# Six dense pairs of a graph layer moved from the second gather's stage to the final scatter's stage

## The diff under test

`NM`, the number of pairs dealt to the second gather's stage, goes from 25 to 19. With it `LATE` goes from 74 to 68: six more pairs run beside the final scatter, which then has 30. `on_vector` also follows `LATE`: a pair from `LATE` on has two of its eight groups of rows normalized on VectorE, one of the second gather's stage has all eight on ScalarE. So pairs 68 to 73 now have the form of the final stage.

```diff
 NA = 14
 NS = 35
-NM = 25
+NM = 19
 VROWS = 2
```

## The computation

```python
def _egnn_conv(x, src, dst, edge_attr, W_msg, W_edge, W_root, b):
    msg = x[src] @ W_msg + edge_attr @ W_edge
    agg = jax.ops.segment_max(msg, dst, num_segments=x.shape[0])
    agg = jnp.where(jnp.isneginf(agg), 0.0, agg)
    return agg + x @ W_root + b

c1 = jax.nn.leaky_relu(_egnn_conv(X, src, dst, edge_attr, W1_msg, W1_edge, W1_root, b1))
c2 = jax.nn.leaky_relu(_egnn_conv(c1, src, dst, edge_attr, W2_msg, W2_edge, W2_root, b2))
x = _layernorm(x + c2, axis=-1)
```

## Where the time went without the edit

| | |
|---|---|
| time, median of 3 | 1244.0 us (1243.3 to 1245.02) |
| the profiled execution | 1246.71 us, span 1244.9 us |
| busy, share of the span | PE 83%, POOL 75%, DVE 66%, ACT 56% |
| granted TensorE clock, mean | 0.728 of 2.4 GHz |
| scatters to the table (196) | first starts at 283.4 us, last at 530.6 us |
| gathers from the table (196) | first at 546.9 us, last at 987.8 us |
| scatters to `out` (196) | first at 989.0 us, last at 1236.3 us |

### One profiled run, no edit

The page is one execution under the profiler, slowest core; times in us unless marked ns, Lnnn a source line. Parts: engine busy times, 40 slices in busy tenths (PEclk is TensorE's granted clock), DMA queues, the critical chain, the costliest instruction groups (busy, mean ns, idle before and its releaser), DMA issues.

```text
span 1244.9 us, 17632 instructions
## 1 busy us (share of the span) xinstructions
PE 1033.2 (83%) x4312; PEld 688.9 (55%) x4312; DVE 822.5 (66%) x1879; ACT 693.0 (56%) x1669; POOL 936.3 (75%) x986
## 2 busy tenths in 40 slices
PE   4777887788999999928988989889898899999920
PEld 2333443445566666616666666666666665666620
DVE  4454454557777777829868777777777777777730
ACT  2454454556566666616656566565665667666630
POOL 7777777777777777777777777777777777777775
PEclk9888778888555555559879888887888885555555
DMA  7887788788999767655564645555555536776520
GB/s 210 268 243 225 203 260 250 227 244 328 379 391 389 258 209 224 210 154 144 151 165 127 166 127 157 162 127 162 147 143 156 144 117 189 219 213 210 185 85 32
DMA packets 105949, 248.96 MB, mean 200 GB/s; under 512 B 26640, under 2 KB 27536, under 8 KB 105848
## 3 DMA queue, kind: packets, MB, share of 16 engines
q1 hardware_dynamic: 67432, 161.21, 41.7%
q0 software_dynamic: 31360, 48.23, 15.5%
q10 hardware_dynamic: 7056, 38.40, 8.1%
HBM read 141.94 MB, written 105.80 MB: 199 GB/s over the span
## 4 chain that ended last, share of the span: by engine, by line
PE 27%; DMA 22%; issue 18%; POOL 18%; ACT 11%; POOLq 2%; DVE 2%; ACTq 0%; DVEq 0%
DMA agg_table<-nat,end_i 7%; DMA out<-nat,end_i 7%; DMA g_src<-in_x,src_i 7%; POOL out L283 6%; POOL g_src L261 5%; ACT yo L605 5%; POOL agg_table L283 5%; PE ps_m L438 5%; PE ps_n L505 4%; PE ps_n L506 4%; PE ps_t L434 4%; PE ps_r L542 2%; PE ps_z L458 2%; PE ps L448 2%; ACT nat L672 2%
## 5 line engine op out<-in xcount | busy, mean ns | idle before, releaser
L458 PEld LDWEIGHTS ps_z<-wr,c1t 97*128 97x128 f32 x1568 | 303.1, 275 | 142.0 <-issue 118.0
L458 PE MATMUL ps_z<-wr,c1t 97*128 97x96 f32 x1568 | 299.2, 356 | 7.6 <-DVE yo L781 7.6
L448 PE MATMUL ps<-xtb,wr 97*96 97x512 f32 x392 | 302.1, 865 | 0.0
L605 ACT ACTIVATE yo<-yo,shift,rstd 128x96 f32<-128x96 f32 x638 | 238.1, 457 | 0.5 <-DVE shift L755 0.5
L283 POOL DMA_INDIRECT out<-nat,end_i x196 | 188.8, 963 | 59.7 <-issue 37.2
L283 POOL DMA_INDIRECT agg_table<-nat,end_i x196 | 188.6, 962 | 59.9 <-issue 50.5
L261 POOL DMA_INDIRECT g_src<-agg_table,src_i x196 | 186.7, 953 | 59.8 <-issue 53.1
L261 POOL DMA_INDIRECT g_src<-in_x,src_i x196 | 185.6, 947 | 60.9 <-issue 50.3
L272 POOL DMA_INDIRECT g_dst<-in_x,own_i x196 | 185.9, 949 | 59.8 <-issue 54.3
L774 DVE TENSOR_TENSOR c1t<-ps,c1t 96x512 f32<-96x512 f32 x196 | 134.3, 685 | 79.3 <-ACT c1t L579 79.1
L739 DVE TENSOR_TENSOR_SCAN mx<-mask,mx,ps_m 96x512 f32<-96x512 f32 x96 | 122.1, 1272 | 97.5 <-PE ps_m L438 97.4
(11 more groups left out here) (60 smaller groups left out, 1161.7 us busy)
## 6 DMA issues: line engine op xcount, KB each, us to landing
xtb<-in_xt SPq DMA_DIRECT2D x98, 384.0 KB, 5.7
xn<-in_x SPq DMA_DIRECT2D x97, 384.0 KB, 5.8
out<-yo SPq DMA_DIRECT2D x97, 384.0 KB, 6.0
agg_table<-zero ACTq DMA_DIRECT2D x48, 768.0 KB, 6.7
mask<-mask_row SPq DMA_DIRECT2D x98, 192.0 KB, 4.3
root_keep<-rt SPq DMA_DIRECT2D x49, 192.0 KB, 3.8
rt<-root_keep SPq DMA_DIRECT2D x49, 192.0 KB
xe<-in_eat SPq DMA_DIRECT2D x98, 64.0 KB
```

The costliest lines, as they stand in the source:

```text
L448: nc.tensor.matmul(ps_1[0:D, h, :], wr1[:, :], xtb[:, k, half(h)], start=True, stop=True).then_inc(d_1, 1)
L458: last = nc.tensor.matmul(ps_z[:, h, row(j)], c1t[:, q % 2, cols(h * HJ + j)], wr2[:, :], start=True, stop=True)
L605: last = nc.scalar.activation(yo[:, q % YR, row(j)], yo[:, q % YR, row(j)], ACT.Identity, bias=shift[:, q % 2, j:j + 1], scale=rstd[:, q % ...
```

## A guess before measuring

GpSimd was taken to bound the second gather's stage, TensorE's pace the final stage's pairs. Six pairs at 6.72 us (40.3) outrun 31 us of slack: 1244.0 + 9 to 11, predicted 1253.5 us, range 1248 to 1257.5.

## Measured

Change in run time: +0.33%.

The kernel with the change takes 1248.59 us (median of 10, 1247.12 to 1249.23), the kernel before beside it 1244.41 us (median of 10): a ratio of 1.0033, 95% interval 1.0023 to 1.0042. The change costs about 4.2 us. The profiled execution took 1249.16 us, with a span of 1247.4 us, 2.5 us more than the span of the one before.

What follows compares the result with a forecast made beforehand.

Steps and rivals of the forecast that it cites:

- the wait that was to bring it: Final scatter: the last chunk's four scatters wait until all 98 pairs are stored, and so start 9 to 11 us late.
- Taking six pairs out of the gather stage returns next to nothing: Second gather's stage: GpSimd bounds it with 352 gathers at 1.26 us, so the final scatter still begins near 989 us.
- Six more pairs take 6 x 6.72 = 40.3 us: Final stage: TensorE is busy throughout at clock 0.50, a store leaves every 6.72 us, so six pairs add 40.3 us.
- a slack of 31 us: Before the change: last pair's store complete near 1201 us, first of the last four scatters at 1232.46 us.
- the first step: Second gather's stage: taking six pairs out returns next to nothing; the final scatter still begins near 989 us.
- If the chunk before the last needs the last pair but one: End of final scatter: that chunk's four scatters (5 us) come in between, making the delay 11 us, not 9.
- The strongest way to the other side: Final stage: TensorE's clock stays high longer, six pairs need 31 us, slack holds them, time 1244; within 0.2% had 0.08.

## Looking back

### Why the direction was right and the reasons were not

The change made the kernel slower by 4.2 us (1244.4 to 1248.6 us, ratio 1.0033). **The main cause is that GpSimd's second gather takes longer**: more of its gathers start early in the 0.69 us for which VectorE runs the edge path's leaky relu, whose inputs both lie in SBUF, and such a gather ends only 0.82 us after that operation. The traced executions with the six pairs spread out of that stage have 14 and 25 such long gathers with 19 pairs, against 5 and 5 with 25. With that operation reading one of its two inputs from PSUM, no gather was long any more and the 19-pair kernel took 1242.7 us against 1242.1 us for the 25-pair one: 3.5 of the 4.2 us were gone. The remaining 0.7 us is not clear of noise. The one such execution that was traced, the slowest, has 5.2 us in which the final scatter waits for stored pairs; that such waits are the whole 0.7 us is not shown. With that wait taken out altogether, the changed kernel still took 1248.0 us. So the direction was forecast rightly, but by luck: the wait that was to bring it had no part in the traced execution.

The prediction's points, one by one.

- *Taking six pairs out of the gather stage returns next to nothing, and the final scatter still begins near 989 us.* This step failed, on both sides. In time on GpSimd it did not return nothing but cost: the final scatter began at 991.6 us in the traced execution, 994.9 in another with the same stage. And on TensorE it gave back 10.5 of the 40.3 us that the six pairs cost later. The edge chunks run behind their gathers: with 25 pairs the lag is 25.4 us at chunk 6 of 49 and still 14.0 at chunk 45, with 19 it is 22.6 and 5.9, and both rise at the end, to 30.2 and 17.1 us. With less of this backlog, the dense work of the final stage started 10.5 us earlier in the traced execution (the store of pair `LATE` - 3, the third before that stage's own, at 1016.5 us against 1027.0). A second sample of each gives 1021.0 against 1025.1, so this head start varies. Taking the six pairs from the first half alone, with the last steps as crowded as before, kept most of it (1019.8 us, in one trace): the backlog, not the last steps, was the larger part.
- *Six more pairs take 6 x 6.72 = 40.3 us in the final stage.* This held: 26 pairs took 171.6 us and 32 took 211.9, from 1040 us on at a granted clock of 0.50, the 1.2 GHz level, as before.
- *The last pair then lands near 1241.2 us, a slack of 31 us is used up, and the last scatters start 9 to 11 us late.* This is the term that was mis-sized, through the first step. The last store was issued at 1228.4 us, 29.8 us later than before, and had landed some 3.9 us before the last chunk's scatters. In the traced execution the last chunk's scatters then started 2.5 us late, all of it brought along from the gather stage, and none was spent in waiting for a pair. The mechanism itself is real and begins just behind this point: with three more pairs moved (16 left in the gather stage), the last store came 24.9 us later again, GpSimd waited for pairs in several chunks, and the kernel took 1269.5 us.
- *If the chunk before the last needs the last pair but one, its four scatters come in between.* They do come in between: with 16 pairs in the gather stage eight scatters follow without a pause after the last wait. But that chunk needs an earlier pair than the last but one: its wait ended at 1251.9 us, and SP, which counts the last pair but one only behind the last store, issued that store at 1253.3.
- *The strongest way to the other side: TensorE's clock stays high for longer.* It did not. The clock fell some 10 us sooner with the change, as the dense work of the final stage began sooner; from 1040 us on it was 0.50 in both. The same 10 us of both traces, before and then after (the third number from the end is the granted clock):

```profile
1020.00:1030.00 10.00, 8.59 (x50) 5.72 (x48) 8.12 (x21) 7.50 (x20) 7.57 (x9) 1.00 0.43 142
```

```profile
1020.00:1030.00 10.00, 8.89 (x27) 5.73 (x28) 7.28 (x21) 7.82 (x22) 7.56 (x9) 0.52 0.51 161
```

What the forecast left out was that GpSimd's 1.26 us per gather is not a constant of the kernel: the 352 gathers of the stage were counted at one price, but the maximum in the group of gathers from the table (1389 ns against a median of 947) already said that something held a few of them, and a change of VectorE's timing could bring more. The Trainium skill, "SBUF — State Buffer", section "Who interferes with whom", says that a VectorE instruction with two SBUF inputs contends with a GpSimd instruction that reads SBUF, and that one with at most one SBUF input, outside certain fast modes, does not. The runs agree on both: gathers that started 0.05 to 0.50 us into the operation ended 0.81 to 0.83 us after it, and with one input in SBUF 26 gathers started under it and none took more than 0.96 us.

Why fewer pairs bring more such meetings was not isolated. What the traces show is this. With 25 pairs, TensorE is behind, the lag goes in even steps (17.6, 18.8, 17.6, 18.8 us over chunks 29 to 32), and with it the operation falls at nearly the same places between two gathers for many chunks, mostly harmless ones: 41 and 43 of the 49 operations start within 0.75 us of the start of the indirect DMA before them, so that the next one, 1.25 us behind it, starts in their last 0.2 us or later. With 19 or 16 pairs 33, 23, 24 and 33 do. With 19 pairs TensorE has caught up and waits for the gathers themselves. The waits of TensorE from 700 to 860 us, before and then after:

```profile
PE ps_n L505 <- DVE c1d L904: 22.8, 9, 2.5
```

```profile
PE ps_n L505 <- DVE c1d L904: 15.4, 9, 2.5
PE ps_t L434 <- DMA g_src<-agg_table,src_i: 13.9, 13, 3.9
```

The lag then jumps between 4 and 13 us, and the operation falls anywhere, also where a gather is about to start. That this is the reason is argued, not shown. One trace speaks against so simple a rule: with 25 pairs and one input in PSUM the lag is large and even too, and only 27 of the 49 operations fall in the harmless part. That the number of long gathers is higher with the smaller backlog was seen in all four traces with 19 or 16 pairs and both inputs in SBUF (13, 14, 21, 25 against 5 and 5). How much of the spread from run to run of the changed kernel comes from it was not measured.

### What to carry to other kernels

When work leaves a stage that another engine bounds, ask two things before counting it as free: whether the engine that loses work was behind at the stage's end, for then the next stage starts earlier by that backlog, and whether its new timing makes its instructions meet those of the bounding engine. A bounding engine whose group shows a maximum well above its median may be held by something; look at what runs on the other engines when the long ones start, before trusting its mean. A VectorE operation with two SBUF inputs beside GpSimd's indirect DMAs is a thing to look for, and reading one input from PSUM took the cost away here (both kernels fell below the one before, to 1242.1 and 1242.7 us), though in the form tried it computes something else.

### What the runs showed of the hardware

An indirect DMA on GpSimd that starts 0.05 to 0.50 us into a 0.69 us operation of VectorE with two SBUF inputs takes up to 1.46 us in place of 0.95. Its end is tied to the end of that operation, 0.82 us behind it, to within 0.02 us in all traces. One that starts in the operation's last 0.2 us ends later than that anyway and takes 0.94 to 1.00 us. Scatters are held like gathers: one that started so at 1018.15 us in the trace of the kernel before took 1.33 us. In the other order hardly anything happens: the same operation, started while a gather was under way, took 0.69 us. Only where the two began within some 0.03 us of each other did it take 0.70 to 0.75 us, and the indirect DMA beside it was then not held. The Trainium skill, "SBUF — State Buffer", section "SBUF: two separate sides", has it that whichever starts first, GpSimd's operation or a VectorE operation with two SBUF inputs, gets the shared pair of ports for the whole instruction, and the other fully blocks. With VectorE first the runs fit this, as an indirect DMA is held until the operation is over. With GpSimd first they do not, as VectorE is not held, and the measurement decides.
